# A transformer block with eight routed experts: context first, gates from unnormed tokens, and one picked expert fewer

**Trace summary.** One profiled execution on the slowest core, in us unless ns is written; L12 is line 12 of the kernel. 1 busy time (PEld: TensorE's weight loads), 2 busy tenths in 40 slices (PEclk: granted clock), 3 DMA queues, 4 the chain that ended last, 5 costly groups with the idle time before them and its releaser, 6 DMA issues.

```text
span 104.0 us, 1801 instructions
## 1 busy us (share of the span) xinstructions
PE 88.6 (85%) x538; PEld 70.5 (68%) x538; DVE 71.3 (69%) x245; ACT 49.9 (48%) x129; POOL 51.1 (49%) x72
## 2 busy tenths in 40 slices
PE   5979999784898959989989999999999997998400
PEld 2335589533743859869969899899999884897300
DVE  5494056996977977948946765798768782416991
ACT  5005668595597924116214678574655644131000
POOL 7379920035007777777600017777777785700000
PEclk9999999998555699999999999999999999999985
DMA  1977999999982111111138500111111311107524
GB/s 21 254 219 277 438 416 424 373 302 386 373 267 66 52 52 52 55 56 53 52 86 253 151 3 22 52 30 38 45 50 47 112 38 44 38 25 201 202 80 125
DMA packets 9561, 15.16 MB, mean 146 GB/s; under 512 B 1136, under 2 KB 7536, under 8 KB 8784
## 3 DMA queue, kind: packets, MB, share of 16 engines
q1 hardware_dynamic: 7504, 12.09, 34.9%
q0 software_dynamic: 1216, 2.17, 6.9%
q10 hardware_dynamic: 832, 0.79, 2.2%
HBM read 10.09 MB, written 4.95 MB: 145 GB/s over the span
## 4 chain that ended last, share of the span: by engine, by line
PE 64%; DVE 18%; DMA 6%; issue 4%; ACT 3%; SPq 1%; POOL 1%; POOLq 0%
PE bank L1077 12%; PE bank L1043 9%; PE bank L1044 8%; PE bank L1045 8%; DMA ctxT_sb<-in_ctxT 6%; DVE x L874 3%; DVE onehot L678 2%; PE bank L1070 2%; PE bank L1087 2%; PE bank L935 2%; PE bank L1027 2%; PE bank L1031 2%; PE bank L954 2%; PE bank L895 2%; PE bank L902 2%
## 5 line engine op out<-in xcount | busy, mean ns | idle before, releaser
L1043 PE MATMUL bank<-xgT,w_hi 128*128 128x288 f32 x64 | 23.0, 360 | 2.1 <-DVE xgT L782 2.1
L375 POOL DMA_INDIRECT expert_rows<-tok,slot x16 | 15.9, 995 | 9.8 <-DVE slot L664 5.2
L383 POOL DMA_INDIRECT parts<-qT,xg x12 | 13.1, 1094 | 13.8 <-ACT qT L515 10.8
L501 ACT ACTIVATE xn<-bank 128x288 f32<-128x288 f32 x32 | 13.1, 410 | 13.0 <-PE bank L1045 13.0
L1044 PE MATMUL bank<-xgT,w_lo 128*128 128x288 f32 x64 | 18.9, 295 | 0.0
L1045 PE MATMUL bank<-xgT,w_hi 128*128 128x288 f32 x64 | 18.9, 295 | 0.0
L790 DVE TENSOR_TENSOR kT<-bank,xn 128x288 f32<-128x288 f32 x24 | 10.9, 454 | 7.7 <-ACT xn L501 7.2
L1043 PEld LDWEIGHTS bank<-xgT,w_hi 128*128 128x128 f32 x64 | 12.1, 188 | 4.6 <-DVE xgT L782 2.1
L984 PE MATMUL bank<-ones 128*128 128x512 bf16 x40 | 13.8, 498 | 1.1 <-DVE ones L567 1.1
L1077 PE MATMUL bank<-kT,w_sb 128*128 128x288 f32 x42 | 13.6, 405 | 0.0
L1044 PEld LDWEIGHTS bank<-xgT,w_lo 128*128 128x128 f32 x64 | 12.1, 190 | 0.5
(11 more groups left out here) (164 smaller groups left out, 166.5 us busy)
## 6 DMA issues: line engine op xcount, KB each, us to landing
w_sb<-in_w1T SPq DMA_DIRECT2D x2, 1024.0 KB, 10.6
w_sb<-in_w3T SPq DMA_DIRECT2D x2, 1024.0 KB, 13.6
w_sb<-in_w2T SPq DMA_DIRECT2D x2, 1024.0 KB, 18.2
expert_rows<-xg SPq DMA_DIRECT2D x1, 1179.0 KB, 17.1
xg<-expert_rows SPq DMA_DIRECT2D x8, 147.4 KB, 3.2
parts<-zeros SPq DMA_DIRECT2D x1, 1024.0 KB, 18.6
x_sb<-in_x SPq DMA_DIRECT2D x2, 256.0 KB, 3.3
w_sb<-parts SPq DMA_DIRECT2D x2, 256.0 KB, 3.8
```

What stands on the lines that cost most here:

```text
L375: nc.gpsimd.indirect_dma_start(expert_rows[:, :], bass.IndirectOffsetOnAxis(ap=slot[:, c, t:t + 1], axis=0), tok[:, c, t, :], None).then_i ...
L383: nc.gpsimd.indirect_dma_start(parts[:, :], bass.IndirectOffsetOnAxis(ap=xg[:, e, k, D:D + 1].bitcast(U32), axis=0), y_sb[e % NY][0:L, k * ...
L501: nc.scalar.activation(sil[j % 2], ps_a[j % 2][:, 0:CAP], ACT.Silu).then_inc(s_sil, 1)
L1043: mm(ps[:, 0:CAP], w_hi[k][:, at], xT[:, 1, :], start=True, stop=False)
```

**Timings so far.**

| what | value |
|---|---|
| median time (3 runs) | 105.94 us (105.77 to 105.99) |
| the profiled execution, its time beside its span | 105.81 us, span 104.0 us |
| PE / DVE / ACT / POOL busy | 85% / 69% / 48% / 49% of the span |
| chain that ended last, by engine | PE 64%, DVE 18%, DMA 6%, issue 4%, ACT 3% |
| first product of the first expert | at 38.40 us |
| first product of the second and the third expert | at 46.16 and 54.52 us |
| granted TensorE clock, slices of 2.6 us from 26.0 us on | 0.8, 0.5, 0.5, 0.5, 0.6, then 0.9 or more |
| TensorE idle just before that | 1.86 us, up to 26.35 us |

**Reference program.**

```
x   = x + attention(layernorm(x), ctx, ctx)        # x: 8 x 128 tokens of 128, ctx: 8 x 120 of 128
xt  = layernorm(x)                                 # 1024 tokens
scores = xt @ gate_w.T                             # 8 experts
top_vals, top_idx = top_k(scores, 2);  top_w = softmax(top_vals)
h   = silu(xt @ w1[e]) * (xt @ w3[e])              # hidden 512, for the tokens of expert e
x   = x + sum over the two experts of top_w * (h @ w2[e])
```

**Patch.** The context's loads, with the small weights, go to ScalarE's queue, in two halves, and the first group's keys and values are computed ahead of the queries. The gate is computed from the residual tokens x1 before they are normed: the mean over the rows of the gate's weights is subtracted from them, which takes the tokens' mean out, and the difference of the two best scores is multiplied by 1/std afterwards. ScalarE norms the rows from x1 with a scale and a shift per row. The splitting of the late experts' weights moves into the loop over experts, and SyncE issues all four loads of the parts at the end. KP goes from 3 to 2, so the third expert's rows come through DRAM.

```diff
-KP = 3
+KP = 2
...
 # sync
-            sp.dma_start(small_sb[:, :], small).then_inc(s_small, 16)
-            sp.dma_start(ctxT_sb[:, :, :], cv).then_inc(s_ctx, 16)
-            sp.dma_start(bv_sb[:, :], bv.rearrange("(o d) -> o d", o=1).broadcast_to([P, D])).then_inc(s_bv, 16)
...
-            weights(w1_sb, w1T, s_w1)
-            weights(w3_sb, w3T, s_w3)
+            for c in range(2):
+                weights(w1_sb, w1T, c, s_w1[c])
+                weights(w3_sb, w3T, c, s_w3[c])
...
-            put_together(sp, (0, 2))
+            sp.wait_ge(s_landed, 1)
+            for q in range(B // 2):
+                sp.dma_start(quarter(part, q), quarter(part_rows, q)).then_inc(s_part[q], 16)
+            store(sp, (0, 2))
...
 # scalar
+            def normalise_rows(g):
+                act.wait_ge(s_shift, g + 1)
+                for t in range(g * TG, (g + 1) * TG):
+                    nc.scalar.activation(tok[:, 0, t, 0:D], x1[:, t, :], ACT.Identity, bias=shift[:, t:t + 1],
+                                         scale=rstd[:, 1, t:t + 1]).then_inc(s_x2n, 1)
...
+            act.dma_start(small_sb[:, :], small).then_inc(s_small, 16)
+            act.dma_start(grp(ctxT_sb, 0), grp(cv, 0)).then_inc(s_ctx[0], 16)
+            act.dma_start(grp(ctxT_sb, 1), grp(cv, 1)).then_inc(s_ctx[1], 16)
...
+            copy_kT(0)
+            copy_v(0)
             copy_xnT(0)
-            copy_kT(0)
+            copy_qT(0)
             copy_xnT(1)
-            copy_qT(0)
             copy_kT(1)
             softmax(0)
-            copy_v(0)
             copy_pT(0)
             softmax(1)
+            high_parts(0, 1)
             copy_pT(1)
-            high_parts(0, 6)
-            copy_x2nT(0)
+            copy_x1T(0)
+            high_parts(1, 2)
+            copy_x1T(1)
+            normalise_rows(0)
             high_rows(0)
             twin_rows(0)
-            copy_x2nT(1)
+            exp_of_difference(0)
+            normalise_rows(1)
+            high_rows(1)
             twin_rows(1)
-            high_rows(1)
-            exp_of_difference(0)
-            high_parts(6, 10)
             exp_of_difference(1)
-            high_parts(10, 16)
+            high_parts(2, 8)
...
                     silu(HC * e + c)
+                    if c % 2 == 0 and e + 4 < E:
+                        high_parts(2 * (e + 4) + c // 2, 2 * (e + 4) + c // 2 + 1)
...
 # vector
+            def shifts(g):
+                dve.wait_ge(s_rstd, G + g + 1)
+                dve_.scalar_tensor_tensor(out=grp(shift, g), in0=grp(meanvar[:, 1], g)[:, :, 0], scalar=-1.0,
+                                          in1=grp(rstd[:, 1], g), op0=ALU.mult, op1=ALU.mult).then_inc(s_shift, 1)
...
+            def scaled_difference(g):
+                dve.wait_ge(s_rstd, G + g + 1)
+                dve_.tensor_tensor(grp(vscaled, g), grp(vdiff, g), grp(rstd[:, 1], g), ALU.mult).then_inc(s_vd, 1)
...
+            dve.wait_ge(s_mean, 1)
+            dve_.tensor_tensor(gate_w[:, :], gwT_sb, ps_mean, ALU.subtract).then_inc(s_gatew, 1)
...
             residual(1)
-            normalise(1, 0, x1, tok[:, 0], s_x2n)
-            norm_stats(1, 1, x1)
-            low_rows(0)
-            normalise(1, 1, x1, tok[:, 0], s_x2n)
+            shifts(0)
             dve.wait_ge(s_const, 15)
             top_two(0)
+            norm_stats(1, 1, x1)
+            scaled_difference(0)
+            slots(0)
             pair_weights(0)
-            slots(0)
+            low_parts(0, 1)
+            shifts(1)
             top_two(1)
+            low_rows(0)
+            scaled_difference(1)
             slots(1)
             dve.wait_ge(s_pick, 2)
             one_hots(0, 0, B)
             low_rows(1)
-            low_parts(0, 2)
+            low_parts(1, 2)
             pair_weights(1)
...
 # tensor
             pe.wait_ge(s_const, 3)
+            mean_weights()
+            keys(0)
+            values(0)
             turn_xn(0)
-            keys(0)
+            queries(0)
             turn_xn(1)
-            queries(0)
             keys(1)
             scores(0)
             queries(1)
-            values(0)
+            values(1)
             scores(1)
             turn_probs(0)
-            values(1)
             attend(0)
-            keep_busy(ps_k, 2)
             turn_probs(1)
+            turn_x1(0)
             attend(1)
-            keep_busy(ps_k, 6)
-            turn_x2n(0)
             gates(0)
-            turn_x2n(1)
-            gates(1)
+            turn_x1(1)
...
+            gates(1)
             count_before(0)
-            keep_busy(ps_av, 4)
+            keep_busy(ps_av, 6)
             count_before(1)
-            keep_busy(ps_av, 6)
+            keep_busy(ps_av, 8)
```

More of the change, by code:

```diff
@@ L92, in build @@
         zeros8 = sb("zeros8", [P, E])
+        mean_of = sb("mean_of", [P, P])
+        gate_w = sb("gate_w", [P, E])
         warm = sb("warm", [P, 1])
@@ L101, in build @@
         rstd = sb("rstd", [P, 2, B])
+        shift = sb("shift", [P, B])
         xn = sb("xn", [P, B, D])
@@ L111, in build @@
         xb = x_sb
-        probs, pT, x2nT = xn[:, :, 0:C], xnT[0:C, :, :], qT
+        probs, pT, x1T = xn[:, :, 0:C], xnT[0:C, :, :], qT
         psums = sb("psums", [P, B])
@@ L124, in build @@
         vdiff = sb("vdiff", [P, B])
+        vscaled = sb("vscaled", [P, B])
         vexp = sb("vexp", [P, B])
@@ L190, in build @@
         ps_rank = [ps_pT, ps_rank]
-        ps_x2n = [ps_turn, ps_v]
+        ps_x1 = [ps_turn, ps_v]
+        ps_mean = ps_rank[1][:, 0:E]
         ps_xT, ps_a, ps_b, ps_y, ps_yr = bank[0], [bank[1], bank[2]], [bank[4], bank[5]], [bank[3], bank[6]], bank[7]
@@ L197, in build @@
         s_small, s_bv = sem("s_small"), sem("s_bv")
-        s_ctx = sem("s_ctx")
-        s_w1, s_w3, s_w2 = sem("s_w1"), sem("s_w3"), sem("s_w2")
+        s_ctx = [sem(f"s_ctx{g}") for g in range(G)]
+        s_w1, s_w3 = ([sem(f"s_{w}_{h}") for h in range(2)] for w in ("w1", "w3"))
+        s_w2 = sem("s_w2")
+        s_mean, s_gatew, s_shift = sem("s_mean"), sem("s_gatew"), sem("s_shift")
         s_raw = sem("s_raw")
@@ L213, in build @@
         s_pTp, s_pT, s_av, s_x1 = (sem(n) for n in ("s_pTp", "s_pT", "s_av", "s_x1"))
-        s_turn2, s_x2nT, s_gate = sem("s_turn2"), sem("s_x2nT"), sem("s_gate")
+        s_turn2, s_x1T, s_gate = sem("s_turn2"), sem("s_x1T"), sem("s_gate")
         s_vd, s_ve, s_pw = sem("s_vd"), sem("s_ve"), sem("s_pw")
@@ L253, in quarter, with store @@
             return t[:, 2 * q:2 * q + 2]
[L255 to L258, removed]
+        def store(eng, quarters):
             for q in quarters:
@@ L275, in _, with weights @@
             xv = x.rearrange("b s d -> s b d")
-            cv = ctxT.rearrange("d (b c) -> d b c", b=B)
             sp.dma_start(grp(x_sb, 0), grp(xv, 0)).then_inc(s_x[0], 16)
             sp.dma_start(grp(x_sb, 1), grp(xv, 1)).then_inc(s_x[1], 16)
-            sp.dma_start(small_sb[:, :], small).then_inc(s_small, 16)
-            sp.dma_start(ctxT_sb[:, :, :], cv).then_inc(s_ctx, 16)
-            sp.dma_start(bv_sb[:, :], bv.rearrange("(o d) -> o d", o=1).broadcast_to([P, D])).then_inc(s_bv, 16)
             half = E * H // 2
-            def weights(w_sb, w, s_w):
-                for c in range(2):
-                    sp.dma_start(w_sb[:, c * half:(c + 1) * half], w[:, c * half:(c + 1) * half]).then_inc(s_w, 16)
-            weights(w1_sb, w1T, s_w1)
-            weights(w3_sb, w3T, s_w3)
+            def weights(w_sb, w, c, s_w):
+                sp.dma_start(w_sb[:, c * half:(c + 1) * half], w[:, c * half:(c + 1) * half]).then_inc(s_w, 16)
+            for c in range(2):
+                weights(w1_sb, w1T, c, s_w1[c])
+                weights(w3_sb, w3T, c, s_w3[c])
             sp.wait_ge(s_empty, 3)
@@ L294, in _ @@
                          xg[:, :, :, :].rearrange("p e k d -> p e (k d)")).then_inc(s_filled, 16)
-            weights(w2_sb, w2T, s_w2)
+            for c in range(2):
+                weights(w2_sb, w2T, c, s_w2)
             sp.wait_ge(s_empty, 4)
@@ L432, in copy_pT, with copy_x1T @@
                 nc.scalar.activation(grp(pT, g), ps_pT[0:C, :], ACT.Copy).then_inc(s_pT, 1)
-            def copy_x2nT(g):
+            def copy_x1T(g):
                 for h in range(2):
@@ L437, in copy_x2nT @@
                     t, w = g * TG + h * TG // 2, TG // 2
-                    nc.scalar.activation(x2nT[:, t:t + w], ps_x2n[h][:, 0:w * P],
-                                         ACT.Copy).then_inc(s_x2nT, 1)
+                    nc.scalar.activation(x1T[:, t:t + w], ps_x1[h][:, 0:w * P],
+                                         ACT.Copy).then_inc(s_x1T, 1)
+            def normalise_rows(g):
[3 more added lines that the diff above has]
+                                         scale=rstd[:, 1, t:t + 1]).then_inc(s_x2n, 1)
             def twin_rows(g):
@@ L451, in exp_of_difference @@
                 act.wait_ge(s_vd, g + 1)
```

(58 more changed lines are left out.)

**After the run.** The kernel now needs 4.1% more time.

The changed kernel took 110.18 us (median, 109.44 to 110.74), the kernel before 105.74 us beside it: slower, ratio 1.0406, 95% interval [1.0372, 1.0440], about 4.3 us. The prediction said slower, 106.8 us; the time lies above its range.

A forecast was written before the change was run, and what follows sets the result against it. Experts' products and the sixteen scatters ahead of loaded rows bound the kernel; the wait eats the earlier start and saved products, leaving the fourth expert's turn unmoved, plus 0.9 us for the clock: 106.8 us, range 104.3 to 108.4.

The forecast's parts named there:

- The scatters set when the third expert can start: Third expert's rows through DRAM: wanted near 47 us, there near 52.8 us, so TensorE stands still 5 to 6 us.
- the landing: Third expert's rows back from DRAM near 52.8 us, about 25 us after a first scatter at about 27.7 us.
- Seven us from the last residual to the first scatter, and no gain ahead of the residual: Front: VectorE and ScalarE operations left after the last residual take 7 us, before 10.3; nothing gained ahead of it.
- The fourth expert's turn 5.75 us behind the third's: TensorE behind the wait: fourth expert's turn near 58.5 us, no earlier than the 58.47 us before the change.
- the clock: TensorE products behind the idle stretch: a lower clock should cost one or two us; 0.9 us taken on the whole.
- The row that the prediction leaned on: TensorE before the change: 1.86 us idle before 26.35 us, then a granted clock near 0.5.
- The case for the other side: First scatter 2 us earlier still and clock holding, so the end follows, at 104.1 us; faster given 0.36.

**Why the prediction was right in its mechanism and too low in its time.**

The main cause of the slowdown: with only two picked experts TensorE reaches the third expert 5.4 us before its rows are back from DRAM, and the products behind that idle stretch run about 1.9 us longer, 1.7 of them by the lower clock. The proof is in the runs. The number of picked experts put from three to two in the old kernel, with nothing else, took 110.58 us (ratio 1.0422, the whole change 1.0406). The changed kernel with three picked experts took 104.72 us, 1.1 us less than the kernel before. And with both dependences on the late rows taken out (the third expert's contribution left out, the weighing of the first two moved one expert later) the changed kernel took 102.95 us instead of 110.18 us: 7.2 us, close to the 5.4 us of waiting and the 1.9 us of slow products together. Without them the change would have been 2.7 us faster than the kernel before; with them it was some 4.3 us slower.

Point by point:

- *The scatters set when the third expert can start.* Right. The prediction put the first scatter at 27.7 us, the landing of the rows at 52.8 us and a wait of 5 to 6 us. Measured were 28.45 us, 53.77 us and 5.4 us. Luck had a part in this. The 25 us from the first scatter to the landing came out at 25.3 us because two errors nearly cancel: the sixteen scatters took 20.6 us from first to last start instead of the 19.5 of before, and the first load landed in 2.26 us instead of 3.2. The wait came out right because both its ends were late: the experts' products started 1.80 us earlier than before, not 3, and the rows landed 1.0 us later than forecast.
- *Seven us from the last residual to the first scatter, and no gain ahead of the residual.* The seven were right (6.86 us). Ahead of the residual there was not "no gain" but a loss of 0.84 us. In the chain that ended last it comes from the new order: the first group's keys and values, and ScalarE's copy of the values, now stand ahead of the queries, so the first scores start at 12.73 instead of 11.63 us although the keys start 1.09 us earlier. The loads of x landed later as well, in 4.5 us instead of 3.3, and the statistics of x began at 4.87 instead of 3.98 us, but that is not on this chain. No run put the old order back alone.
- *The fourth expert's turn 5.75 us behind the third's.* Too short: 7.68 us. This term assumed full speed, and the clock was then charged apart with 0.9 us "on the whole", halfway between falling and not falling. It fell: products started every 0.24 instead of 0.13 us until 57.4 us, and the same part of an expert took 6.02 instead of 4.13 us, 1.9 us more. When products of ones kept TensorE busy through the wait, it held its clock, that part took 4.36 us, and the kernel took 108.19 us, 2.0 us less by the medians. The Trainium skill, "TensorE: Matmul & The Clock Gate", section "HAM oscillation — how this bites in real kernels", describes this pattern: a wait for a DMA between two groups of products lets the clock fall, and the next group starts slow. The trace agrees: a granted clock of 0.70 on the mean in the 6 us behind the wait, 1.00 when it was filled. The row that the prediction leaned on spoke for the full price. In the kernel before the clock stood at 0.50 from 25.5 us on, still inside the idle stretch that ended at 26.35 us, and stayed there past 35 us, with TensorE at work again. (The slices in the table of the kernel before begin at 23.4 us, not at 26.0.)
- *Missed altogether: ScalarE's work around the third expert.* The prediction never asked what the splitting of weights, moved into the loop, stands in front of. From the second expert's output turn (the turning of its finished results) to the third's the kernel took 6.62 us, where an expert of the kernel before took 5.76 for the same part. With the splitting put behind the copies that the next expert starts with, this stretch took 6.16 us; the total, 109.61 us, is not clear of noise. So 0.46 us of the 0.9 are the splitting by the traces, and the rest is open.

The failed step is therefore three terms of the sum, not its direction: the clock, priced at 0.9 us where the slow products cost 1.9; ScalarE's work in the loop, put at nothing where that stretch lost 0.9; and the landing, 52.8 us where it was 53.77, most of it from the time ahead of the residual that was put at no change. The prediction expected 0.9 us; the profiled execution shows 3.8. The three make up the difference: 1.0 us the landing, 1.0 us the slow products beyond the 0.9, 0.9 us the stretch with ScalarE's work. The medians differ by 4.4 us since the changed kernel's executions spread from 109.44 to 110.74 us and the profiled one lies low among them. The case for the other side, 104.1 us, comes to about 104.0 us by its own terms and lies below the stated range either way; neither of its conditions came true.

The earlier front did not help where it was meant to: with three picked experts it was worth 1.1 us. With two, the rows landed 1.5 us earlier than in the old kernel with two picked experts, but the total hardly moved (1.0406 and 1.0422, intervals overlap). Of these 1.5 us, 0.65 were lost in the stretch behind the second expert's output turn, 6.62 us against 5.97 in the old kernel with two picked experts, where no weights are split in the loop; the rest is about as large as the uncertainty of the two times.

A limit of the proof: how far the scatters would have to be ahead in a kernel that keeps all results was not tried. The run without waits gives only the bound, 102.95 us.

**What to carry to other kernels.**

When work moves from an engine that has it at once to a path through DRAM, write down when the last piece of that path lands and when its first reader wants it, and then look for the second reader: here the weighing of earlier results hung on the same landing, and removing the first wait alone brought only 4.2 of 7.2 us. In this kernel an idle stretch of TensorE of some 5 us cost the slow products behind it as well (1.9 us on top of 5.4, in another execution more), and half the price was too little. Before work is moved onto an engine "with slack", ask which copy it will stand in front of: here splitting weights ahead of the next expert's copy cost 0.46 us in the trace.

**What the runs showed of the hardware.**

A scatter of 128 rows of 524 bytes occupied GpSimd for 0.96 us, at times up to 1.43, with 0.30 us to the next: sixteen took 19.53 us from the first start to the last in the kernel before and 20.62 us in the changed one. The last landed 2.31 us after its issue, and a load of 147 KB behind it 2.26 us after its own. The Trainium skill, "DMA: Bandwidth & Descriptors", section "Anatomy of one DMA — SWDGE (gpsimd) path", gives a fit of 2.0 us plus bytes at 436 GB/s, and puts most of the 2.0 us down to the confirmation of the last write; for 67 KB that is an estimate of 2.15 us, near the 2.31 us of this trace.

The low clock behind an idle stretch did not cost the same each time: the same products behind a wait of 5.4 us took 6.02 us at a mean granted clock of 0.70 in one execution (changed kernel) and 7.27 us at 0.57 in another (old kernel, two picked experts), against 4.36 us at 1.00 when the wait was filled.

The loads of x, at the head of SyncE's queue, landed in 4.5 us instead of 3.3 in the changed kernel. Two things were new beside them: the small weights and the context on ScalarE's queue, and the large weights directly behind x on SyncE's. Which of the two slowed them no run shows.
